# Three residual-row buffers in an attention and mixture-of-experts kernel, with the row maxima packed into 32 columns

### What is the reference?

```python
# x: (8, 256, 256)
x = x + attn0(layernorm(x))      # 16 query heads, 8 key/value heads of 16, rope, softmax
x = x + moe(layernorm(x))        # 8 experts, top 2, hidden 176, plus a shared expert of 352
x = x + linear_attn(layernorm(x))
x = x + ternary_ffn(layernorm(x))

# inside attn0
scores = einsum('bsdkg,btdk->bkgst', q, k) / sqrt(256)
w = softmax(scores)              # over t
ctx = einsum('bkgst,btdk->bkgsd', w, v)
return ctx @ W_O.T
```

### Which lines change?

The maxima of a batch are 32 columns (16 heads, two tiles of tokens), and are kept as 32 columns in place of 512. One transpose with 32 output partitions takes the place of four, the copy to `nmT` has 32 partitions of 128 elements in place of 128 of 512, and each of the two DMAs reads 16 partitions of 128 elements in place of 4 of 512. The room holds a third `xW` buffer of 512 columns per partition; the batches use the three in turn, and the load of batch b+3 follows the store of batch b. Of the semaphores, three that marked DVE steps of a later phase are merged into one (`prep_dve`).

```diff
-LATE = 27968
+LATE = 27968 - 512
+MID = 3
...
-        xW = [sb(f"xW{i}", NT * D) for i in range(2)]
+        xW = [sb(f"xW{i}", NT * D) for i in range(MID)]
...
-            nmx = sb("nmx", 4 * P, F32, inner)
-            nmT = sb("nmT", 4 * P, F32R, inner)
+            nmx = sb("nmx", HEADS * NT, F32, inner)
+            nmT = sb("nmT", P, F32R, inner)
+            sb("to_probs", 8 * P - HEADS * NT - P - NT * D, F32, inner)
...
+        def max_col(h, kg):
+            return (h * KV + kg) * NT
...
-            for b in range(2):
+            for b in range(MID):
                 sp.dma_start(v2(xW[b], NT), x_b[b]).then_inc(xw_in[b], 16)
...
             def mid_out(b):
                 sp.wait_ge(o_xs, b + 1)
-                sp.dma_start(xs_b[b], v2(xW[b % 2], NT)).then_inc(xs_out[b % 2], 16)
-                if b + 2 < BATCHES:
-                    sp.wait_ge(xs_out[b % 2], 16 * (b // 2 + 1))
-                    sp.dma_start(v2(xW[b % 2], NT), x_b[b + 2]).then_inc(xw_in[b % 2], 16)
+                sp.dma_start(xs_b[b], v2(xW[b % MID], NT)).then_inc(xs_out[b % MID], 16)
+                if b + MID < BATCHES:
+                    sp.wait_ge(xs_out[b % MID], 16 * (b // MID + 1))
+                    sp.dma_start(v2(xW[b % MID], NT), x_b[b + MID]).then_inc(xw_in[b % MID], 16)
...
-                take(bS[0], nmT[:, :], a_nm, b + 1, a_nmT)
+                take(bS[0][0:HEADS * NT, 0:P], nmT[0:HEADS * NT, :], a_nm, b + 1, a_nmT)
                 act.wait_ge(a_nmT, b + 1)
                 for h in range(2):
-                    act.dma_start(max_row(h).bitcast(F32), nmT[64 * h:64 * h + 4, :].bitcast(F32)).then_inc(nm_in, 16)
+                    act.dma_start(max_row(h).bitcast(F32), nmT[max_col(h, 0):max_col(h + 1, 0), :].bitcast(F32)).then_inc(nm_in, 16)
...
-                dst = nmx[:, g * 2 * P:(g + 1) * 2 * P].rearrange("p (st h n) -> p h st n", st=NT, h=2)[:, h, :, a]
+                c = max_col(h, 2 * a + g)
+                dst = nmx[:, c:c + NT]
...
-                x = xW[b % 2]
-                dve.wait_ge(xw_in[b % 2], 16 * (b // 2 + 1))
+                x = xW[b % MID]
+                dve.wait_ge(xw_in[b % MID], 16 * (b // MID + 1))
...
                 pe.wait_ge(a_max, at(b, 16, 16))
-                for i in range(4):
-                    ins = tr(bS[0][:, i * P:(i + 1) * P], nmx[:, i * P:(i + 1) * P])
-                ins.then_inc(a_nm, 1)
+                tr(bS[0][0:HEADS * NT, 0:P], nmx[:, :]).then_inc(a_nm, 1)
```

More of the change, by code:

```diff
@@ L264, in build @@
         block = ctx.enter_context(nc.Block())
-        xl_in, xw_in, xs_out = (ring(n, 2) for n in ("xl_in", "xw_in", "xs_out"))
+        xl_in, xw_in, xs_out = ring("xl_in", 2), ring("xw_in", MID), ring("xs_out", MID)
         c_in = {n: sem(f"{n}_in") for n in ("ident", "rope", "shared", "b1", "b2", "b3", "b4")}
         e_in, qkv_in = ring("e_in", E_LOADS), ring("qkv_in", KD)
-        setup, setup_r, bias_r, nm_in = sem("setup"), sem("setup_r"), sem("bias_r"), sem("nm_in")
+        setup, setup_r, nm_in = sem("setup"), sem("setup_r"), sem("nm_in")
         wa_rest_lo = sem("wa_rest_lo")
@@ L283, in build @@
         scat, h_out, id_zero, ix_in = ring("scat", 2), sem("h_out"), sem("id_zero"), ring("ix_in", 4)
-        m_tab, m_pick, m_rows = sem("m_tab"), sem("m_pick"), sem("m_rows")
+        m_tab, m_pick = sem("m_tab"), sem("m_pick")
         m_in, m_out = ring("m_in", 4), ring("m_out", 4)
@@ L287, in build @@
         q_abs_act, q_abs_dve, q_tot, q_thr, q_w, q_hi, q_lo = (sem(f"q_{n}") for n in ("abs_act", "abs_dve", "tot", "thr", "w", "hi", "lo"))
-        w_gate = sem("w_gate")
+        prep_dve = sem("prep_dve")
+        GATES, ROW_NUMBERS, BIASES = TOPK, TOPK + 1, TOPK + 2
         xb_in, gat, o_out = ring("xb_in", 4), ring("gat", 2), ring("o_out", 4)
@@ L688, in _ @@
             pool.wait_ge(m_dn, NTILE)
-            pool.wait_ge(m_rows, 1)
+            pool.wait_ge(prep_dve, ROW_NUMBERS)
             for i in range(4):
@@ L1214, in prep @@
                 for k in range(TOPK):
-                    ops.tensor_tensor(wv[:, :, k, :], wv[:, :, k, :], s0, ALU.mult).then_inc(w_gate, 1)
+                    ops.tensor_tensor(wv[:, :, k, :], wv[:, :, k, :], s0, ALU.mult).then_inc(prep_dve, 1)
                 yield
@@ L1234, in prep @@
                 link(ops.tensor_tensor(row_f[:, :], row_f[:, :], picked[0], ALU.add))
-                ops.tensor_tensor(row[:, :], row_f[:, :], row_l[:, :], ALU.add).then_inc(m_rows, 1)
+                ops.tensor_tensor(row[:, :], row_f[:, :], row_l[:, :], ALU.add).then_inc(prep_dve, 1)
                 for _ in range(3):
@@ L1239, in prep @@
                 ops.scalar_tensor_tensor(out=br_r[:, :], in0=br_h[:, :].bitcast(F32), scalar=br_f[:, 4 * D + P:4 * D + P + 1], in1=br_f[:, 0:4 * D],
-                                         op0=ALU.mult, op1=ALU.add).then_inc(bias_r, 1)
+                                         op0=ALU.mult, op1=ALU.add).then_inc(prep_dve, 1)
                 yield
@@ L1271, in results @@
                 if b == 0:
-                    dve.wait_ge(w_gate, TOPK)
+                    dve.wait_ge(prep_dve, GATES)
                 for k in range(TOPK):
@@ L1644, in _ @@
             pe.wait_ge(setup_r, 2)
-            pe.wait_ge(bias_r, 1)
+            pe.wait_ge(prep_dve, BIASES)
             def wB(part, at_, k, width, a, z):
```

### Where does the old version spend its time?

The page is one execution under the profiler, slowest core; times in us unless marked ns, Lnnn a source line. Parts: engine busy times, 40 slices in busy tenths (PEclk is TensorE's granted clock), DMA queues, the critical chain, the costliest instruction groups (busy, mean ns, idle before and its releaser), DMA issues.

```text
span 673.6 us, 10482 instructions
## 1 busy us (share of the span) xinstructions
PE 520.6 (77%) x3562; PEld 420.4 (62%) x3562; DVE 419.5 (62%) x1057; ACT 278.1 (41%) x587; POOL 281.8 (42%) x385
## 2 busy tenths in 40 slices
PE   3565878888888889887767798894367888898866
PEld 2442545656565656556457797884256778887765
DVE  3532646857576767568347856694467778786542
ACT  2415454554637373633422455642023243433322
POOL 3445150736455462612224646521665654433200
PEclk9556969999999999988988989898588999999987
DMA  8500000010201010100341356234411101100000
GB/s 312 247 17 17 1 17 17 24 42 2 64 1 48 1 34 16 34 17 1 97 179 40 114 122 193 75 91 141 126 34 31 48 17 31 49 17 17 17 1 31
DMA packets 31636, 40.09 MB, mean 60 GB/s; under 512 B 9664, under 2 KB 27584, under 8 KB 30688
## 3 DMA queue, kind: packets, MB, share of 16 engines
q1 hardware_dynamic: 26304, 25.83, 11.5%
q0 software_dynamic: 4432, 9.33, 5.3%
q10 hardware_dynamic: 848, 4.26, 1.9%
HBM read 27.25 MB, written 12.03 MB: 58 GB/s over the span
## 4 chain that ended last, share of the span: by engine, by line
PE 49%; DVE 23%; ACT 10%; DMA 6%; issue 4%; ACTq 1%; POOL 1%; SPq 0%; DVEq 0%; POOLq 0%
PE bank_c L1458 4%; ACT pT L817 3%; PE bank_s L1355 3%; DVE nmx L1045 3%; PE bank_s L1489 3%; PE bank_c L1439 3%; PE bank_p L1355 3%; PE bank_g L1359 3%; PE bank_p L1359 2%; PE bank_g L1361 2%; PE bank_g L1360 2%; PE bank_p L1361 2%; PE bank_p L1360 2%; PE bank_p L1734 2%; PE bank_p L1735 2%
## 5 line engine op out<-in xcount | busy, mean ns | idle before, releaser
L817 ACT ACTIVATE pT<-bank_s 128x512 f32<-128x512 f32 x128 | 69.5, 595 | 40.6 <-PE bank_s L1489 40.1
L1045 DVE TENSOR_REDUCE nmx<-bank_c 128x2 f32<-128x512 f32 x75 | 51.6, 688 | 35.1 <-PE bank_c L1458 31.2
L645 POOL DMA_INDIRECT xt<-h_rows,tb_x x39 | 37.7, 967 | 44.2 <-PE bank_s L1355 25.8
L542 POOL TENSOR_TENSOR rt<-raw,rope_sb 128x384 f32<-128x384 f32 x14 | 14.0, 1002 | 93.3 <-ACT raw L754 73.1
L1458 PE MATMUL bank_c<-kT,qT 64*128 64x256 f32 x150 | 39.0, 341 | 15.4 <-DVE nmx L1045 14.8
L1458 PEld LDWEIGHTS bank_c<-kT,qT 64*128 64x128 f32 x150 | 23.3, 194 | 36.9 <-DVE nmx L1045 30.4
L1489 PE MATMUL bank_s<-qT,kT 64*128 64x512 f32 x128 | 36.9, 515 | 10.5 <-ACT pT L817 6.5
L685 POOL DMA_INDIRECT yg<-y_rows,row x32 | 31.6, 989 | 28.4 <-DMA y_rows<-yt 19.8
L1045 DVE TENSOR_REDUCE nmx<-bank_s 128x2 f32<-128x512 f32 x53 | 34.5, 685 | 12.0 <-PE bank_c L1458 6.3
L1745 PE MATMUL bank_c<-w3q,fT_hi 128*128 128x256 f32 x96 | 27.2, 316 | 13.3 <-DVE fT_lo L967 13.3
L1359 PE MATMUL bank_p<-we_hi,mh_hi 128*128 x78 | 29.7, 380 | 9.7 <-DVE mh_lo L967 9.6
(11 more groups left out here) (297 smaller groups left out, 1784.2 us busy)
## 6 DMA issues: line engine op xcount, KB each, us to landing
y_rows<-yt SPq DMA_DIRECT2D x39, 128.0 KB, 1.9
we_raw<-in_w_e SPq DMA_DIRECT2D x4, 1216.0 KB, 12.9
xL<-in_x SPq DMA_DIRECT2D x8, 256.0 KB, 2.9
xW<-in_x SPq DMA_DIRECT2D x8, 256.0 KB, 2.8
h_rows<-hB SPq DMA_DIRECT2D x8, 256.0 KB
x_mid<-xW SPq DMA_DIRECT2D x8, 256.0 KB, 2.2
xB<-x_mid SPq DMA_DIRECT2D x8, 256.0 KB, 4.3
out_y<-xB SPq DMA_DIRECT2D x8, 256.0 KB, 2.1
```

The costliest lines, as they stand in the source:

```text
L645: ops.indirect_dma_start(xt[i % 4][:, :], None, h_d[:, :], bass.IndirectOffsetOnAxis(ap=tb_x[:, i:i + 1], axis=0)).then_inc(m_in[i % 4], 16)
L817: ops.activation(probs(a, h, tc), bS[h], ACT.Exp).then_inc(a_exp, 1)
L1045: ops.tensor_reduce(dst, first_bank(b, u).rearrange("p (st n) -> p st n", st=NT), AX.X, ALU.max, negate=True).then_inc(a_max, 1)
```

### How long did it take before?

| what | value |
|---|---|
| time, median of 3 | 675.93 us |
| all 3 times | 674.74, 675.93, 860.32 us |
| span of the profiled execution | 673.6 us |
| PE busy | 520.6 us, 77% of the span |
| DVE busy | 419.5 us, 62% |
| ACT busy | 278.1 us, 41% |
| POOL busy | 281.8 us, 42% |
| chain that ended last | PE 49%, DVE 23%, ACT 10%, DMA 6%, issue 4% |

### What was predicted before the run?

PE, DVE and ACT were taken to share the first phase's chain, PE with the largest part. 675.9 - 8.3 (removed wait) - 2.8 (packed maxima) = 664.8 us; predicted 665 us, 8 chances in 10 between 659 and 671 us.

### Did it help?

New time over old: 0.9895, so faster.

| what | before | with the change |
|---|---|---|
| median of 20 runs each | 676.24 us | 669.0 us |
| lowest and highest | 673.03 and 860.32 us | 663.62 and 674.43 us |
| ratio, 95% interval | | 0.9895 [0.9872, 0.9918] |
| span of the profiled execution | 673.6 us | 667.4 us |
| PE busy | 520.6 us | 517.5 us |

The ratio says 1.05% faster, 7.1 us of 676.24, with 5.5 to 8.7 us by its interval. The forecast was 665 us, a gain of 10.9 us, in a range of 659 to 671 us.

The account below looks back on a forecast made before the run.

Parts of the forecast that it names:

- The main cause: End of the first phase: the third buffer removes DVE's whole wait for the last batch's residual rows, 8.3 us.
- The row numbers and gathers behind it: Last expert tiles: waits for row numbers might give back part of the 8.3 us, but should move with the batch.
- The packed maxima: Each of eight batches: fewer transposes and a shorter copy save 0.7 us, 5.6 us in all, half counted, 2.8 us.
- The forecast's way to the slower side: Maxima transfers of sixteen short rows land 2 us later, PE waits in eight batches: 16 us more, 683.6 us; over 2% slower: 0.03.

### Why was the prediction right, and where it was off?

- **The main cause was named rightly.** The main cause of the gain is one removed wait. The kernel before stalled once: the residual rows of the last batch could be loaded only after the rows of the batch two before had been stored from the same buffer, and DVE stood idle for 8.28 us until they landed. PE lost 9.5 us by it. With three buffers the load is issued at 282.0 us in place of 351.10 and the wait is gone. With that wait removed by other means and nothing else changed (two buffers, the last batch's rows taken from the buffer in which they already lay) the kernel took 672.19 us against 679.47, a ratio of 0.9858 [0.9809, 0.9908]; with the third buffer and the old maxima the ratio was 0.9868 [0.982, 0.9915]. That is 9.6 and 9.0 us for a term that the forecast put at 8.3 us, which lies inside both intervals.
- **Why that store was late, the forecast did not ask.** The rows to be stored were ready when an addition that began at 313.85 us was done, and were stored at 348.84, because SP, which issues in a fixed order, had the first output tile of the experts ahead of them and waited 15.0 us for it. Without that tile ahead, the store could have been issued near 333.5 us (348.47 less the 15.0 us) and the load have landed near 338.4 (with 2.24 us for the store and 2.66 for the load, as measured), 7 us before DVE stood idle. This is an estimate: no experiment moved the store ahead of the tile. It is an untested rival to the third buffer as a cure, and it would need no memory.
- **The row numbers and gathers behind it moved along, as forecast.** The load of row numbers took 5.32 us in place of 5.40 and began 7.0 us earlier. From the addition of the last batch's rows to the end, 319.8 us became 319.9 us (673.6 - 353.78 and 667.4 - 347.51).
- **The packed maxima were sized rightly as far as the runs can tell, by a wrong picture of where.** The forecast took half of 0.7 us in each of eight batches, 2.8 us. With the packed maxima alone the kernel took 678.58 us against 679.47, a ratio of 0.9964 [0.9929, 0.9999], about 2.4 us, and anything from 0.1 to 4.8 us fits. That the size came out is in part luck, since the gain does not come from every batch: in the trace of the change the 2.7 us are all won by the third batch's copy (123.21 to 120.50 us), and none after the fourth: from there to the seventh copy 110.30 us passed before and 110.12 us after. In the later batches ACT's next work on the engine waited for PE's next transposes, as in the fourth batch 1.27 us before and 1.61 us after: the 0.34 us by which the copy is shorter went into that wait. Why the first three batches gained 1.0, 1.0 and 0.7 us was not tested.
- **Transfers in shorter rows did no harm.** The forecast's way to the slower side was that sixteen rows in place of four land later and hold PE up in all eight batches. PE's longest wait for them fell from 3.8 to 2.9 us, and it had one such wait, as in the kernel before.
- **What the sum left out, and why the gain was 7.1 and not 10.9 us.** In all three traces of the changed kernel ACT stood idle near 150 us, before the exponential of the router's scores, for 7.5, 10.2 and 5.2 us (and 3.2 us before a later copy), until a signal came that PE alone raises; in the trace of the kernel before it waited 3.5 us, until PE's product was there. In the first of them ACT began 4.05 us after the end that the profile models for PE's product, and the changed kernel fell from 2.71 us ahead to 1.75 us behind. By that trace the account is -2.7 (packing) +4.5 (this idle time) +0.6 (drift from the fourth to the eighth copy) -8.6 (the removed wait and the stretch around it) -0.5 and +0.6 (the rest), which is -6.2 us after rounding, as the two spans say. Without the 4.5 us it would have been -10.7, near the forecast. The packed maxima with two buffers and the last rows from their first buffer had both gains and not this idle time, and took 668.81 us against 679.19, a ratio of 0.9819 [0.9766, 0.9872]. Beside it the changed kernel took 671.97 us, 0.9888 [0.984, 0.9937]. These intervals overlap, so the cost of the idle time rests on the traces and is not clear of the noise in the times.
- **What stays open.** Why PE's signals came late there. The long form appears in three of three traces with the third buffer and the packed maxima together, and in none with one of them or neither (one trace each). But a shorter form is wider spread: ACT's wait for the products of PE behind the router's scores was 2.7 us in this stretch of the kernel before, 2.6 us in each of the next three batches, and 3.8 to 4.1 us in the four variants. And in all eight traces the record of signals has holes here, 3.9 us long in the kernel before (152.48 to 156.33 us), 7.2, 8.5 and twice (4.6 and 3.1 us) in the three of the changed kernel, and 4.2 to 4.9 us in the variants. Some instructions that raise a signal ran inside them, so the record itself is incomplete there. In every kernel a packet of instructions is fetched slowly just before: in the changed kernel it is the only one between 139 and 141 us,

```profile
q8 instruction: 1, 0.02, 32.9%
```

  a share of 16 engines' 2 us, so 10.5 us for 0.02 MB. In the kernel before the like packet, between 142 and 144 us, took 25.7% of the same, 8.2 us, and in the packed kernel without the third buffer 36.4%, 11.6 us, with no long wait of ACT. So a slow fetch alone does not make the difference, and ACT's start 0.03 us after the signal speaks against a late fetch for ACT. The hole ended 2.4 to 5.6 us behind the end of that packet in all eight traces; whether the two have a common cause, or whether a fetch for PE was late, was not tried. The Trainium skill, "Runtime: NRT & Kernel Launch", section "Instruction fetch mechanics", says that each engine's instruction memory is a FIFO refilled in blocks of 16 KiB by the sequencer's own DMA queue while the current block runs. The trace agrees on the size for this packet, 0.02 MB, and has packets of 0.01 MB as well; that an engine stalls when the block is late is not stated by a releaser in any trace here.

### What carries over to other kernels?

A buffer too few costs something only where a load lands late: here seven of eight batches never waited for their rows, and DVE lost 8.3 us at the eighth because its load stood behind a late store. Look at which batch waits before adding a buffer for all, and ask of the store why it was late: here it was ready 34 us before its queue, which issues in order, came to it. Data that already lie in another buffer may serve, as here, without memory. A shorter instruction on an engine that waits right behind it for another engine gained nothing in the later batches here; count it only where others wait for that instruction or the engine has no wait behind it. And when a trace shows less gain than the removed wait, lay the traces side by side at one instruction of each batch: the step at which the lead changes shows where the rest went. A releaser that the profile cannot name is not yet a cause outside the core: look up in the program who raises what the instruction waits for.

### What did the hardware show that was not expected?

- An idle time of ACT of 5 to 10 us at the same instruction in three executions of one program, and in none of four variants of it or the kernel before, though PE's product for it had ended by the profile's model. The signal for which ACT waited, raised by PE alone, is recorded about 4 us after that end (153.03 against 149.01 us in the first trace). It cost 4.5 us of the change's gain there.
- A packet of instructions of 0.02 MB took 8.2 to 12.3 us in one stretch of every kernel, while a packet of that queue between 100 and 105 us took 1.4% of 16 engines' 5 us, 1.1 us, in the kernel before. Just before it a store of 256 KB was issued, at 140.64 us in the kernel before and 137.92 us in the changed one.
- A stall can cost more than its length, since TensorE ran slower behind it here. Between 355 and 365 us the granted clock was 0.74 in the kernel before, after its wait, and 1.00 in the changed kernel, as the windows of each show:

```profile
355.00:365.00 10.00, 7.48 (x45) 7.46 (x46) 7.07 (x27) 3.20 (x7) 5.86 (x7) 0.74 0.10 26
```

```profile
355.00:365.00 10.00, 8.22 (x55) 7.71 (x53) 7.46 (x29) 3.59 (x11) 3.58 (x5) 1.00 0.28 76
```

  The four transposes behind the wait took 1.11 us in the kernel before and 0.65 us in the changed one. The forecast had no term for this. It may be one reason why removing the 8.3 us wait gave 9.0 to 9.6 us when done alone, but that difference is smaller than the intervals.
